# The MLP of a two-layer block computed for two units at a time, first product in rounded halves

### Which function is being tuned?

```python
h = shift_token(x)
mu = h.mean(-1, keepdims=True)
var = h.var(-1, keepdims=True)
h = (h - mu) / jnp.sqrt(var + 1e-05) * lg + lb
h = h @ w1 + b1                 # 256 -> 2 * 682
a, g = jnp.split(h, 2, axis=-1)
h = a * jax.nn.gelu(g, approximate=False)
x = x + h @ w2 + b2             # 682 -> 256
```

### Which lines change?

The first product runs in odd iterations, for two units at once: 256 columns of `hT` move past each block of `w1`, and both are held in a rounded high part and a low part. ScalarE makes the normalised turned rows and rounds them; GpSimd subtracts to get the low part. `w1` is cut into its parts once for each layer. The gates of a pair are written into `hid` and multiplied there. The second product runs in the next even iteration, once for each unit of the pair. Layer outputs, last step and stores follow one iteration later, and the loop drains over four iterations where it had three. To make room, the turned probabilities go back to `prob`, and the inverse sums go into `oT`.

```diff
-            for i in range(UNITS, UNITS + 3):
+            for i in range(UNITS, UNITS + 4):
...
+        def pairs(i):
+
+            n = i.low // 2
+            return (Chunk(i.k - 1, n - 1) if i.c == 1 and 1 <= n < UNITS // 2 + 1 else None,
+                    Chunk(i.k - 2, n - 2) if i.c == 0 and 2 <= n < UNITS // 2 + 2 else None)
...
+            def low_h(m):
+
+                pool.wait_ge(mlp_act.sem, mlp_act.at("hh", m))
+                pool.tensor_tensor(halved(hT[:, 1, :, m.parity, :]), hT_f, hT[:, 0, :, m.parity, :], ALU.subtract)\
+                    .then_inc(halves_pool.done("hl"), 1)
...
+            def cut_w1(l):
+
+                act.wait_ge(w1_loaded, 16 * W1_DMAS * (l + 1))
+                for at in W1_PARTS[l]:
+                    ins = copy(halved(w1_s[:, 0, :, at]), w1_in[:, 1, :, at])
+                ins.then_inc(setup_act.done(f"w1_{l}"), 1)
...
+                    ins = act.activation(hT_f[:, c, :], mlp_bank[1][:, c * P:(c + 1) * P], ACT.Identity,
+                                         bias=offset[:, c:c + 1], scale=gain[:, c:c + 1])
+                ins.then_inc(mlp_act.done("hf"), 1)
...
+                copy(halved(hT[:, 0, :, m.parity, :]), hT_f).then_inc(mlp_act.done("hh"), 1)
...
+            def cut_w1(l):
+                dve.wait_ge(setup_act.sem, setup_act.at(f"w1_{l}", ONCE))
+                for at in W1_PARTS[l]:
+                    ins = dve.tensor_tensor(halved(w1_s[:, 1, :, at]), w1_in[:, 1, :, at], w1_s[:, 0, :, at], ALU.subtract)
...
-            def hidden(m, b, at, first, count):
-
-                for j in range(count):
+            def hidden(p, step, b, blocks):
+
+                for n, j in enumerate(blocks):
                     for c in range(DC):
-                        ins = mm(b[:, (at + j) * P:(at + j + 1) * P], w1_s[:, c, (first + j) * P:(first + j + 1) * P],
-                                 hT_n[:, c, :], c == 0, c == DC - 1)
-                return ins
+                        ins = mm3(b[:, n * 2 * P:(n + 1) * 2 * P], w1_s[:, :, c, j * P:(j + 1) * P],
+                                  hT[:, :, c, :, :].rearrange("p a t i -> p a (t i)"), c == 0, c == DC - 1)
+                ins.then_inc(hid_pe.done(step), 1)
...
-                if m is not None:
-                    first_gates(m)
-                if m is not None:
-                    hidden(m, mlp_bank[1], 0, 0, 4).then_inc(mlp_pe.done("a0"), 1)
+                if first is not None:
...
+                    pe.wait_ge(halves_pool.sem, halves_pool.at("hl", m))
...
+                    hidden(first, "g01", mlp_bank[0], (GATE0, GATE0 + 1))
+                    pe.wait_ge(mlp_act.sem, mlp_act.at("hf", m))
+                    hidden(first, "g23", mlp_bank[1], (GATE0 + 2, GATE0 + 3))
+                if second is not None:
...
+                    mlp_out(second, 0, mlp_bank[1], 0, HC)
```

More of the change, by code:

```diff
@@ L538, in body @@
                 mix, _, y = linear(i)
+                first, second = pairs(i)
                 if 2 <= i.low + 1 < NW:
@@ L580, in body @@
                     store_rows(i)
[L581 to L585, removed]
                 if fin is not None:
@@ L588, in body @@
                     rows = row(w)
[L589 to L594, removed]
                     sp.wait_ge(s_stored, 16 * (w.number() + 1))
+                    if w.low > 0:
+                        sp.wait_ge(fin_dve.sem, fin_dve.at("out", w.back(1)))
                     sp.dma_start(s_in[:, :], s_d[rows, :]).then_inc(s_loaded, 16)
@@ L602, in body @@
                 if mix is not None:
+                    sp.wait_ge(mix_pool.sem, mix_pool.at("ksmear", mix))
+                    for top, end in SHIFTS:
+                        sp.dma_start(k_prev[top + 1:end + 1, :], k_carry[top:end, :]).then_inc(k_shifted, 16)
+                if mix is not None:
                     sp.wait_ge(mix_dve.sem, mix_dve.at("kadd", mix))
                     sp.dma_start(k_prev[0:1, :], k_carry[P - 1:P, :]).then_inc(k_shifted, 16)
-                if mlp_u is not None and mlp_u.low == NW - 1:
-                    sp.wait_ge(mlp_pe.sem, mlp_pe.at("ga", mlp_u))
-                    load_w1(1)
+                if first is not None:
+                    if first.back(1).exists():
+                        if pair_layer(first.back(1)) == 0:
+                            sp.wait_ge(x2_stored, 32 * first.number())
+                        else:
+                            sp.wait_ge(fin_dve.sem, fin_dve.at("u", window(fin)))
+                    sp.wait_ge(att_dve.sem, att_dve.at("x1", mlp_u))
+                    sp.dma_start(x2[:, :, :], x1[:, :, :]).then_inc(x1_kept, 16)
+                if fin is not None and i.c == 1:
+                    w = window(fin)
+                    sp.wait_ge(fin_dve.sem, fin_dve.at("out", w))
+                    sp.dma_start(out_f[row(w), :], x_in[:, :]).then_inc(out_stored, 16)
                 if proj is not None and proj.low == NW - 1:
@@ L614, in body @@
                     sp.wait_ge(att_dve.sem, att_dve.at("x1", a))
-                    for first, last in SHIFTS:
-                        sp.dma_start(x1_shift[first + 1:last + 1, p, :], x1[first:last, p, P:D])\
+                    for top, end in SHIFTS:
+                        sp.dma_start(x1_shift[top + 1:end + 1, p, :], x1[top:end, p, P:D])\
                           .then_inc(shifted[p], 16)
@@ L622, in body @@
                         sp.dma_start(x1_shift[0:1, 1 - p, :], last).then_inc(shifted[1 - p], 16)
[L623 to L626, removed]
+                if second is not None and pair_layer(second) == 0:
+                    for t in range(2):
+                        sp.wait_ge(out_dve.sem, out_dve.at(f"x{t}", second))
+                        sp.dma_start(x2_d[row(i.back(4 - t)), :], x2[:, t, :]).then_inc(x2_stored, 16)
+                if fin is not None and i.c == 0:
+                    w = window(fin)
+                    sp.wait_ge(fin_dve.sem, fin_dve.at("out", w))
+                    sp.dma_start(out_f[row(w), :], x_in[:, :]).then_inc(out_stored, 16)
+                if first is not None and first.low == NW // 2 - 1:
+                    sp.wait_ge(hid_pe.sem, hid_pe.at("a4", first))
+                    load_w1(1)
                 if att_u is not None and att_u.low == NW - 1:
@@ L629, in body @@
                     load_wo(1)
-                if mlp_u is not None and mlp_u.low == NW - 1:
-                    sp.wait_ge(mlp_pe.sem, mlp_pe.at("w2", mlp_u))
+                if second is not None and second.low == NW // 2 - 1:
+                    sp.wait_ge(out_pe.sem, out_pe.at("w1", second))
                     load_w2(1)
@@ L694, in body @@
                                        rot_scale[layer(u)][:, :, :, :], ALU.mult).then_inc(proj_pool.done("table"), 1)
+                if mlp_u is not None and i.c == 1:
+                    low_h(mlp_u)
                 if one is not None:
@@ L713, in body @@
                     ins.then_inc(proj_pool.done("other"), 1)
+                if mlp_u is not None and i.c == 0:
+                    low_h(mlp_u)
                 if one is not None:
@@ L815, in turned @@
                 act.wait_ge(att_pe.sem, att_pe.at("t" + step, a))
[L816 to L824, removed]
+                h = STEP_HEADS[step][0]
@@ new lines, in turned, with turned_h @@
+                copy(prob[:, h:h + 3:2, :], b[:, :].rearrange("p (j i) -> p j i", j=2)).then_inc(att_act.done("t" + step), 1)
+            def turned_h(m):
+                act.wait_ge(mlp_pe.sem, mlp_pe.at("ht", m))
+                if m.low == 0:
+                    act.wait_ge(setup_dve.sem, setup_dve.at("mlp_cols", ONCE))
+                gain, offset = norm_cols(6 + 2 * layer(m)), norm_cols(7 + 2 * layer(m))
+                for c in range(DC):
+                    ins = act.activation(hT_f[:, c, :], mlp_bank[1][:, c * P:(c + 1) * P], ACT.Identity,
+                                         bias=offset[:, c:c + 1], scale=gain[:, c:c + 1])
+                ins.then_inc(mlp_act.done("hf"), 1)
+                if m.back(2).exists():
+                    act.wait_ge(hid_pe.sem, hid_pe.at("a4", Chunk(m.k - 2, m.low // 2 - 1)))
+                act.wait_ge(mlp_act.sem, mlp_act.at("hf", m))
+                copy(halved(hT[:, 0, :, m.parity, :]), hT_f).then_inc(mlp_act.done("hh"), 1)
@@ L826, in turned_x, with final_tanh @@
+            def final_tanh(f):
+                p = Chunk(f.k - 2, f.low // 2)
+                act.wait_ge(out_dve.sem, out_dve.at(f"x{f.parity}", p))
+                if window(f).low > 0:
+                    act.wait_ge(fin_dve.sem, fin_dve.at("us", window(f).back(1)))
+                act.activation(y_tanh[:, :], x2[:, f.parity, :], ACT.Tanh, scale=0.5).then_inc(fin_act.done("tanh"), 1)
             def turned_x(proj):
@@ L871, in body @@
                     exps("b0", a)
+                if m is not None and i.c == 1:
+                    turned_h(m)
                 if proj is not None:
@@ L874, in body @@
```

(125 more changed lines are left out.)

171 lines of the change are left out of this document (88 added, 83 removed).

### Where does the old version spend its time?

The page is one execution under the profiler, slowest core; times in us unless marked ns, Lnnn a source line. Parts: engine busy times, 40 slices in busy tenths (PEclk is TensorE's granted clock), DMA queues, the critical chain, the costliest instruction groups (busy, mean ns, idle before and its releaser), DMA issues.

```text
span 1911.9 us, 47395 instructions
## 1 busy us (share of the span) xinstructions
PE 1869.6 (98%) x14922; PEld 1638.6 (86%) x14922; DVE 1522.7 (80%) x4570; ACT 1210.9 (63%) x2796; POOL 969.2 (51%) x941
## 2 busy tenths in 40 slices
PE   5899999999999999999999999999999999999998
PEld 3788888888888888888888888888888898888887
DVE  5887787887877877878877788878788887788875
ACT  3565666666656756656666567666666666666664
POOL 2554545645545545446455455454455554464552
PEclk9999999999999999999999999999999999999999
DMA  6011000010000100000211111110111111111100
GB/s 203 20 35 31 22 27 27 25 33 21 29 27 22 33 30 22 27 27 26 67 62 50 40 35 43 36 34 29 41 36 44 36 33 30 41 36 44 36 27 29
DMA packets 81410, 72.47 MB, mean 38 GB/s; under 512 B 13998, under 2 KB 74604, under 8 KB 81356
## 3 DMA queue, kind: packets, MB, share of 16 engines
q1 hardware_dynamic: 81356, 71.79, 12.3%
HBM read 42.38 MB, written 16.78 MB: 31 GB/s over the span
## 4 chain that ended last, share of the span: by engine, by line
PE 86%; issue 5%; DVE 5%; ACT 2%; POOL 1%; DMA 1%; SPq 0%; DVEq 0%; POOLq 0%; ACTq 0%
PE bank L1460 50%; PE bank L1465 19%; PE bank L1472 13%; PE bank L1507 3%; ACT xT L784 1%; DVE mix_work L1073 1%; DMA k_prev<-k_carry 0%; DVE prob L1014 0%; DVE mix_work L1312 0%; POOL small_h L660 0%; POOL small_y L660 0%; POOL k_carry L720 0%; DVE mix_work L1072 0%; DVE wqkv_s L1187 0%; DVE xh L1001 0%
## 5 line engine op out<-in xcount | busy, mean ns | idle before, releaser
L1460 PE MATMUL bank<-hT_n,w_s 128*128 128x128 f32 x2816 | 357.3, 279 | 2.8 <-ACT hT_n L881 0.9
L1460 PEld LDWEIGHTS bank<-hT_n,w_s 128*128 128x128 f32 x2816 | 333.7, 192 | 24.3 <-issue 11.1
L809 ACT ACTIVATE prob<-prob,row_min 128x256 f32<-128x256 f32 x512 | 257.4, 508 | 150.4 <-DVE row_min L1014 149.5
L1465 PE MATMUL bank<-wqkv_s,xT 128*128 128x512 f32 x1152 | 318.4, 412 | 3.8 <-DVE xT L1198 1.3
L1465 PEld LDWEIGHTS bank<-wqkv_s,xT 128*128 128x128 f32 x1152 | 206.7, 191 | 53.0 <-DVE wqkv_s L1187 3.0
L660 POOL TENSOR_TENSOR inv_norm<-sq_clip,half_neg 128x8 f32<-128x8 f32 x128 | 233.1, 1821 | 7.7 <-DVE sq_clip L1260 7.6
L710 POOL TENSOR_TENSOR rot_other<-raw,rot_t 128x256 f32<-128x256 f32 x256 | 184.4, 751 | 94.8 <-ACT raw L784 94.8
L1014 DVE CUSTOM_DVE_ANT_0 prob<-bank,table,inv_norm 128x256 f32<-128x256 f32 x512 | 226.5, 479 | 1.3 <-issue 0.9
L1460 PE MATMUL bank<-w_s,hid 128*128 128x256 f32 x768 | 200.0, 384 | 0.0
L660 POOL TENSOR_TENSOR small_y<-small_y,half_neg 128x1 f32<-128x1 f32 x32 | 17.9, 559 | 333.5 <-DVE small_y L1451 333.5
L1472 PE MATMUL bank<-table,prob 128*128 128x128 f32 x1280 | 183.0, 274 | 1.6 <-ACT pT L784 1.2
(11 more groups left out here) (179 smaller groups left out, 4099.9 us busy)
## 6 DMA issues: line engine op xcount, KB each, us to landing
k_prev<-k_carry SPq DMA_DIRECT2D x32, 224.0 KB, 2.5
x_s<-in_L_attn_x SPq DMA_DIRECT2D x32, 128.0 KB, 2.1
rot_s<-in_rotary SPq DMA_DIRECT2D x64, 64.0 KB, 2.0
rows_normalised<-xh SPq DMA_DIRECT2D x32, 128.0 KB, 1.7
y_n<-rows_normalised SPq DMA_DIRECT2D x32, 128.0 KB, 2.1
x_between_layers<-x SPq DMA_DIRECT2D x32, 128.0 KB, 1.7
s_between_passes<-s_out SPq DMA_DIRECT2D x32, 128.0 KB, 1.7
x_s<-x_between_layers SPq DMA_DIRECT2D x32, 128.0 KB, 2.1
```

The lines of the kernel that those rows point to most:

```text
L809: ins = act.activation(prob[:, h, :], prob[:, h, :], ACT.Exp, bias=row_min[:, h:h + 1], scale=-1.0, accum_out=row_sum[:, h:h + 1])
L1460: return pe.matmul(out, lhsT, rhs, start=first, stop=last)
L1465: ins = pe.matmul(out, halved(left[:, a]), halved(right[:, b]), start=first and n == 0, stop=last and n == 2)
```

### How fast was the old version?

| | |
|---|---|
| median of three runs | 1915.78 us (1911.82 to 1915.8) |
| the profiled execution | 1913.63 us, span 1911.9 us |
| TensorE (PE) busy | 1869.6 us, 98% |
| VectorE busy | 1522.7 us, 80% |
| ScalarE busy | 1210.9 us, 63% |
| GpSimd busy | 969.2 us, 51% |
| TensorE in the chain that ended last | 86% |
| granted TensorE clock | 0.998 |

### Faster or slower?

Run time went up by 0.61%.

Over 14 runs of each on the same chips the changed kernel takes 1927.63 us (median; 1918.05 to 1931.0) and the kernel before 1914.74 us (1910.11 to 1916.19). The ratio is 1.0061, with a 95% interval of 1.0045 to 1.0077. It is slower by 0.6%. The forecast was 1895 us, with a range of 1871 to 1921.

A forecast was written before the change was run, and what follows sets the result against it. TensorE, busy 98% of the span, was taken as the bound: 45 us saved by narrower passes, less about 8 for weight cuts, about 8 for the drain and 9 for waits, net about 20 less: 1895 us, range 1871 to 1921.

The forecast's parts named there:

- I allow 9 us for waits: Allowance for new waits, given with the narrow fit in odd iterations and GpSimd's later work slipping by nearly a microsecond.
- off the path: VectorE and ScalarE were to get fewer, wider instructions that do not decide the time; no size was given.
- the new chain to the turned rows: Odd iterations: two copies, a rounding copy and a GpSimd pass take about 2.3 us, fitting narrowly into 2.8 us.
- The price of the passes: First product on TensorE: 127 to 137 ns per 256-column pass, saving 1.4 us a pair, 45 us over 32 pairs.
- The rival that the weight load makes a pass 150 ns: First product: unhidden weight load makes passes 150 ns, saving vanishes, waits and drain give 1935 us; slower overall had chance 0.24.
- The drain: End of the loop: one more iteration, with two units' MLP and little beside it, costs about 8 us.
- The cuts of the weights: Rounded weights cut twice, with extra ScalarE copies and VectorE subtraction before rows the next projection needs: about 8 us in all.

### Why was the prediction wrong?

**Main cause.** TensorE waits for VectorE. The change moves 0.85 us of VectorE work (a sum over the queries of the linear attention and its product with `head_eps`) from the odd to the even iteration, ahead of the decay scores, which are blocks of the linear attention that VectorE multiplies by a table. TensorE must wait for the second block before it can make the next product, `p`. In the old kernel that block ended at 713.99 us of the span and `p` began at 714.05: there was no slack. In the changed kernel TensorE waits there about 1.0 us in each of 32 pairs, 33.0 us in all, where it had waited 2.1 us in all. With the second block made first, and nothing else changed, the kernel took 1884.7 us: 43 less than as changed (1927.6), and 29 less than the kernel before beside it (1914.0). The same reordering in the old kernel was worth nothing (ratio 0.9995), and the move alone made the old kernel 24 us slower (1938.2). The move is not the whole of the wait: with the sum put back it fell from 33.0 to 10.3 us, and the time to 1908.3 us.

**The step that failed** is "I allow 9 us for waits", with the sentence behind it that VectorE and ScalarE get fewer, wider instructions, "off the path". I looked for waits at the new chain to the turned rows, in the odd iteration, and passed over the reordered list of VectorE's steps in the diff. Measured were 31 us more idle time on TensorE in 53 of the 64 iterations, and 26.2 us of its waits there are at `p`, a product whose work the change doesn't touch. VectorE's busy time hardly changed (1531.6 us for 1522.7), but it was on the path: the order of its work decides when `p` can start.

**The price of the passes was nearly right.** Forecast 127 to 137 ns for a 256-column pass of rounded halves, measured 125 ns. Forecast 1.4 us less TensorE work in a pair; from start to start the first product of a pair takes 8.5 us where it took 10.2, which is 1.7 us less. TensorE's busy time says 1.41 us a pair in the changed kernel (37.3 us in 53 iterations) and 1.67 with the second block made first (1488.6 us for 1532.9). The passes are the same in both, so the first of these figures agrees with the forecast by luck: the busy time of the changed kernel holds some time that goes with the wait. The Trainium skill, "TensorE: Matmul & The Clock Gate", section "Back-to-back issue gap", gives an isolated matmul N / 2.4 + 2.5 ns at full clock, which by estimate is 109 ns for 256 columns; the trace has 125 here, and the trace decides. The rival that the weight load makes a pass 150 ns and eats the saving is refuted. Its time, 1935 us, came near the measured one for another reason.

**The new chain to the turned rows** (two copies, a rounding copy, a GpSimd pass) fits narrowly, as forecast. The first product starts 2.8 us after the rows were turned, before as after; GpSimd's pass measured 744 ns and ended some 0.3 us before that product began.

**The drain was mis-sized.** Forecast about 8 us. From the last attention scores to the end the old kernel took 40.8 us (1871.1 to 1911.9) and the changed one 57.1 (1870.8 to 1927.9): 16.3 more. The timelines of TensorE, first the kernel before:

```profile
1898.05 0.41 PE L1472 MATMUL bank<-table,h_n 128*128 128x128 f32 x2 [0.43 <-DVE x L1436]
1899.36 5.18 PE L1460 MATMUL bank<-hT_n,w_s 128*128 128x128 f32 x44 [0.90 <-ACT hT_n L881]
1904.42 2.86 PE L1460 MATMUL bank<-w_s,hid 128*128 128x256 f32 x12
```

The changed kernel:

```profile
1898.96 0.44 PE L1555 MATMUL bank<-table,h_n 128*128 128x128 f32 x2 [1.90 <-DVE h_n L1337]
1905.10 10.31 PE L1548 MATMUL bank<-hT,w_s 128*128 128x256 f32 x66 [5.70 <-POOL hT L807]
1916.06 5.45 PE L1543 MATMUL bank<-w_s,hid 128*128 128x256 f32 x24 [0.65 <-DVE hid L1178]
```

The way from the turned rows to the first product grew by 4.8 us (6.14 for 1.31). ScalarE and GpSimd are behind it, as their timelines show:

```profile
1900.67 0.42 ACT L904 ACTIVATE y_tanh<-x 128x256 f32<-128x256 f32 x1 [6.00 <-DVE x L1186]
1900.99 0.79 ACT L877 ACTIVATE h_n<-bank,cols 128x128 f32<-128x128 f32 x2
1901.87 0.42 ACT L828 ACTIVATE hT<-h_n 128x256 fp32r<-128x256 f32 x1
...
1902.67 0.83 POOL L706 TENSOR_TENSOR y_n<-y_n,out_w_s 128x256 f32<-128x256 f32 x1 [0.66 <-DVE y_n L1373]
1903.65 0.72 POOL L711 TENSOR_TENSOR s_out<-y_n,out_b_s 128x256 f32<-128x256 f32 x1
1904.33 0.72 POOL L807 TENSOR_TENSOR hT<-h_n,hT 128x256 fp32r<-128x256 f32 x1
```

ScalarE's order has a step of the final output (`y_tanh`) first, so the turned rows, there since 1899.4, are taken at 1900.99. They are rounded at 1902.29, but in GpSimd's order the low half comes after two passes for the linear attention and starts at 1904.33. Then the first product covers two units (5.9 us longer to the second product's start), and so does the second (2.6). Part of this runs at half clock: the granted clock from 1813 us on is 0.95, before it was 0.99. No run took the drain apart; this is read from the trace alone.

**The cuts of the weights** were forecast at 8 us in all. The start of the kernel, with the first cut in it, came out 1.4 us shorter, and the boundary of the layers 7.6 us longer. Most of that is not the cut: iteration 32, two ahead of the second cut, took 37.1 us where it had taken 32.35. The load of the projection weights came 1.09 us late there and the projection 1.77 us late after it, and 1.3 us later TensorE's clock fell to half (1.2 GHz) for 13.7 us. With that load issued earlier iteration 32 took 31.4 us, but the time fell only to 1923.7 us, with overlapping intervals. What the cuts cost by themselves no run shows.

**What stays open:** with the sum put back in the odd iteration the kernel took 1908.3 us and still waited 10.3 us for the decay scores. From the start of the attention scores to the end of the second block it was then 3.92 us, where it had been 3.46 before the change and 4.24 with it. The gates of two units, now at the end of the odd iteration, are the likely rest, since they stand in the same queue with almost no idle time behind them; no run moved them alone. Nor are all of the 43 us that the reordering took off this wait: about 33 lie in the 53 steady iterations, and 6 at the boundary of the layers, where the clock stood at half for 3.4 us in place of 13.7.

### What carries over to other kernels?

When the bounding engine is busy 98%, its waits may be short only because others finish just in time, as here: look for the results that arrive with no slack, and check in the diff, line by line, whether any operation was moved ahead of one of them, even in a part that the change is not about. If an engine's order must take in more work, make first the piece that the bounding engine waits for; here this turned 13 us of loss into 29 us of gain without removing any work. A change that joins units in pairs can pay for it once more at the end, where the last pair has little beside it; here the end grew by 16 us.

### What did the runs show of the hardware?

- A pass of 256 columns with rounded float32 operands took 125 ns, one of 512 columns 233 ns: 108 ns for 256 columns more, so some 17 ns of a pass do not shrink with it. That is less than the 20 to 40 ns that were assumed.
- The granted clock of TensorE fell from 2.4 to 1.2 GHz in short stretches of the changed kernel: at 943.2 us for 13.7 us, 1.3 us after the engine had stood idle 1.77 us for its rounded weights; at 1875.0 us for 3.4 us, at the end of an idle time of 2.41 us; and at 1902.3 us for 6.8 us, within one of 5.70 us. Not every such wait brought it: the kernel before stood idle 1.60 us ahead of 1874.42 us and kept the full clock. The changed kernel took 1918.05 us in an execution at a mean granted clock of 0.995 and 1931.0 us in one at 0.991. In the kernel before, the mean was 0.996 to 0.998. So idle time of the bounding engine may cost twice: once as waiting, once as half clock after it.
